# Second weight matrix laid by output quarters, its raw blocks in the slots of the gate weight ring

## The edit

The matrix `w2t` keeps its place, but its columns are laid by quarters of the output channels: the quarter j is one run of 8,192 elements per partition, where before each of 32 row groups held all 1,024 channels. `output` reads a half as two runs of 256 elements. The gate stage's other buffers (`y1B`, `v`, `gb`) move to the lower part of `w2t`, and the gate weight ring to its upper end, over the last quarters. Five more raw buffers `wq` lie over ten slots of the ring: three of them take blocks 2 to 4 when groups 151, 153 and 156 have ended, two take blocks 8 and 9 when groups 158 and 159 have. The sequence of buffers is given by a table; ring buffers are used until block 23, the last eight blocks go through four buffers as before. The first block still waits for the last gate. The first two output tiles are computed tile by tile instead of half by half, and the loads are issued in another order.

```diff
--- before.py
+++ after.py
@@ -109,20 +109,17 @@
 F = fill_table()
 
 
-def halves_done(i, oh):
-
-    if i < 2:
-        return 1 + i + 2 * oh
-    return 2 * i + oh + 1
+
+
+
+W2_SEQ = [0, 1, 9, 10, 11, 4, 2, 3, 7, 8, 5, 6, 0, 1, 9, 10, 7, 8, 5, 6, 0, 1, 9, 10, 5, 6, 0, 1, 5, 6, 0, 1]
+W2_SLOT = [3, 5, 7, 9, 1]
 
 
 def w2_prev(i):
 
-    if i < 7:
-        return None
-    if i < 16:
-        return i - 7
-    return i - 4
+    before = [k for k in range(i) if W2_SEQ[k] == W2_SEQ[i]]
+    return before[-1] if before else None
 
 
 def build_nc():
@@ -192,7 +189,7 @@
         s_e = [sem(f"s_e_{i}") for i in range(3)]
         s_w1s = [sem(f"s_w1s_{i}") for i in range(3)]
         s_w1u = sem("s_w1u")
-        s_w2s = [sem(f"s_w2s_{i}") for i in range(7)]
+        s_w2s = [sem(f"s_w2s_{i}") for i in range(12)]
         s_w2u = sem("s_w2u")
         s_hmm = sem("s_hmm")
         s_gel = sem("s_gel")
@@ -213,10 +210,11 @@
         xs = [at(f"xs{i}", 18688 + 4096 * i, [128, D], F32) for i in range(4)]
         xnb = [at(f"xnb{i}", 35072 + 2048 * i, [128, D], BF16) for i in range(2)]
         w2t = at("w2t", 65536, [128, 32 * D], BF16)
-        wb = [at(f"wb{i}", 65536 + 2048 * i, [128, D], BF16) for i in range(NW)]
-        y1B = at("y1B", 88064, [128, KO * WB], BF16)
-        v = [at(f"v{i}", 105472 + 4352 * i, [128, WB], F32) for i in range(2)]
-        gb = [at(f"gb{i}", 114176 + 8352 * i, [128, 2 * GW], F32) for i in range(2)]
+        y1B = at("y1B", 65536, [128, KO * WB], BF16)
+        v = [at(f"v{i}", 82944 + 4352 * i, [128, WB], F32) for i in range(2)]
+        gb = [at(f"gb{i}", 91648 + 8352 * i, [128, 2 * GW], F32) for i in range(2)]
+        wb = [at(f"wb{i}", 108544 + 2048 * i, [128, D], BF16) for i in range(NW)]
+        wq = [at(f"wq{i}", 108544 + 2048 * W2_SLOT[i], [128, D], F32) for i in range(5)]
         acc = [at(f"acc{i}", 139136 + 4160 * i, [128, 1040], F32) for i in range(2)]
         h = at("h", 131072, [128, 32 * 512], BF16)
         HX = [at(f"HX{i}", 147456 + 4096 * i, [128, D], F32) for i in range(4)]
@@ -262,14 +260,11 @@
                 return 4 if j % 2 == 0 else 2
             return RING[(2 * (j - 5) + 1) % 3]
 
-        W2BUF = [S[1], S[2], HX[0], HX[1], HX[2], an[0], an[1]]
-
-        def w2_buf(i):
-            return i % 7 if i < 14 else (0, 1, 5, 6)[(i - 14) % 4]
+        W2BUF = [S[1], S[2], HX[0], HX[1], HX[2], an[0], an[1]] + wq
 
         def w2_count(i):
 
-            return sum(1 for k in range(i + 1) if w2_buf(k) == w2_buf(i))
+            return W2_SEQ[:i + 1].count(W2_SEQ[i])
 
         def tbank(f):
             return 1 if f >= F["acc", 15, 0] else f % 2
@@ -354,13 +349,17 @@
                     e.wait_ge(s_x1[0], 32)
                     e.wait_ge(s_y2, 4)
                 elif i < 5:
-                    e.wait_ge(s_w1u, (31, 32, 30)[i - 2])
-                elif i < 7:
+                    e.wait_ge(s_gmm, (172, 174, 177)[i - 2])
+                elif i < 8:
+                    e.wait_ge(s_w1u, (30, 31, 32)[i - 5])
+                elif i < 10:
+                    e.wait_ge(s_gmm, (179, 180)[i - 8])
+                elif i < 12:
                     e.wait_ge(s_st[0], 128)
                     e.wait_ge(s_st[1], 128)
                 else:
                     e.wait_ge(s_w2u, w2_prev(i) + 1)
-                b = w2_buf(i)
+                b = W2_SEQ[i]
                 e.dma_start(W2BUF[b][:, :], w2_d.ap()[i, :, :]).then_inc(s_w2s[b], 16)
 
             def load_xr(i):
@@ -434,26 +433,32 @@
                 if g == 150:
                     store_x1(3)
                 if g == 153:
+                    load_w2(2)
                     load_ca(4)
                     load_cx(4)
-            load_w1(29)
-            load_w1(30)
-            load_w1(31)
-            load_w2(4)
-            load_w2(2)
-            load_w2(3)
+                    load_w1(29)
+                    load_w1(30)
+                if g == 155:
+                    load_w2(3)
+                    load_w1(31)
+                if g == 157:
+                    load_w2(4)
+            for i in range(5, 8):
+                load_w2(i)
             load_e(5)
+            load_w2(8)
+            load_w2(9)
             store_an(15)
-            for i in range(5, 14):
+            for i in range(10, 15):
                 load_w2(i)
             load_e(6)
-            for i in range(14, 18):
-                load_w2(i)
+            load_w2(15)
+            load_w2(16)
             store_x1(4)
-            for i in range(18, 22):
+            for i in range(17, 21):
                 load_w2(i)
             load_e(7)
-            for i in range(22, 32):
+            for i in range(21, 32):
                 load_w2(i)
             load_ca(5)
             load_xr(0)
@@ -752,7 +757,7 @@
                         e.wait_ge(s_gel, 32 * b + ko + 1)
                     t = e.matmul(Op[i % 2][:, oh * 512:(oh + 1) * 512],
                                  h[:, ko * 512 + sub * 128:ko * 512 + (sub + 1) * 128],
-                                 w2t[:, ko * D + oh * 512:ko * D + (oh + 1) * 512],
+                                 _ap(w2t, oh * 16384 + ko * 256, [[32 * D, 128], [8192, 2], [1, 256]]),
                                  start=(ko == 0), stop=(ko == 31))
                 t.then_inc(s_omm, 1)
 
@@ -762,15 +767,10 @@
                     fill_acc(15, 0)
                 if mg == 4:
                     fill_acc(15, 1)
-            for oh in range(2):
-                output(0, 0, oh)
-                output(0, 1, oh)
-            for sub in range(2, 4):
-                output(0, sub, 0)
-                output(0, sub, 1)
-            for b in range(1, 4):
-                for mg in range(32):
-                    hidden(b, mg)
+            for b in range(4):
+                if b:
+                    for mg in range(32):
+                        hidden(b, mg)
                 for sub in range(4):
                     output(b, sub, 0)
                     output(b, sub, 1)
@@ -912,11 +912,13 @@
                     e.wait_ge(s_add, adds(79))
                 if qt == 0:
                     e.wait_ge(s_e[(0, 1, 0, 2)[j]], (48, 48, 64, 16)[j])
-                b = w2_buf(i)
+                    if j >= 2:
+                        e.wait_ge(s_w2u, i)
+                b = W2_SEQ[i]
                 e.wait_ge(s_w2s[b], 16 * w2_count(i))
                 row = (S[0], HX[3], S[0], S[4])[j]
                 c = qt * 16 + 9 + 2 * j
-                e.scalar_tensor_tensor(_ap(w2t, qt * D + j * 256, [[32 * D, 128], [8 * D, 4], [1, 256]]),
+                e.scalar_tensor_tensor(_ap(w2t, j * 8192 + qt * 256, [[32 * D, 128], [2048, 4], [1, 256]]),
                                        _ap(row, 0, [[D, 128], [256, 4], [1, 256]]), oddT[:, c:c + 1],
                                        _ap(W2BUF[b], 0, [[D, 128], [256, 4], [1, 256]]),
                                        MUL, ADD).then_inc(s_w2u, 1)
@@ -929,7 +931,7 @@
                     e.wait_ge(s_b2, 16)
                 for oh in range(2):
                     c = slice(oh * 512, (oh + 1) * 512)
-                    e.wait_ge(s_omm, halves_done(i, oh))
+                    e.wait_ge(s_omm, 2 * i + oh + 1)
                     e.tensor_tensor(p[:, c], p[:, c], S[0][:, c], ADD).then_inc(s_ob, 1)
                     e.wait_ge(s_ob, 2 * i + oh + 1)
                     t = e.bn_stats(bb[:, oh * 6:oh * 6 + 6], p[:, c])
@@ -1189,7 +1191,7 @@
                 if m == 0:
                     e.wait_ge(s_b1, 16)
                 if b == 0 and mg >= 16:
-                    e.wait_ge(s_w2u, (10, 11, 12, 16)[mg // 4 - 4])
+                    e.wait_ge(s_w2u, (7, 8, 8, 16)[mg // 4 - 4])
                 e.wait_ge(s_hmm, m + 1)
                 e.activation(h[:, mg * 512:(mg + 1) * 512], Hp[m % 3][:, :], AF.Gelu,
                              bias=b1c[:, mg:mg + 1]).then_inc(s_gel, 1)
```

## What the kernel has to compute

```python
# x: (2, 8192, 1024); gate_W: (9*1024, 1024); value_W: (1024, 1024); W1: (4096, 1024); W2: (1024, 4096)
def attn(x):
    v = einsum('bld,ed->ble', x, value_W)
    stacked = stack([v] + [roll(v, -s, axis=1) for s in (-32, -16, -4, -1, 1, 4, 16, 32)], axis=2)
    gates = sigmoid(einsum('bld,ed->ble', x, gate_W)).reshape(B, L, 9, D)
    return layernorm(sum(stacked * gates, axis=2)) * gamma + beta
def ffn(x):
    lt = x[:, 1:17, :]; even = lt[:, ::2, :]; odd = lt[:, 1::2, :]
    m1 = (even[:, :4, :, None] * odd[:, :4, None, :]).reshape(B, H, D)
    m2 = (even[:, 4:, :, None] * odd[:, 4:, None, :]).reshape(B, D, H)
    h = gelu(x @ W1.T + scale * einsum('bsd,bhd->bsh', x, m1) + b1)
    return h @ W2.T + scale * einsum('bsh,boh->bso', h, m2) + b2
x = x + layernorm(attn(layernorm(x)))
x = x + layernorm(ffn(layernorm(x)))
```

## Baseline

| What | Value |
|---|---|
| Time, median of 3 runs | 1099.39 us (1092.54 to 1112.84) |
| Profiled execution, its own time / span of its slowest core | 1094.11 us / 1092.5 us |
| Spans of the 8 cores | 1080.7 to 1092.5 us |
| TensorE matmul busy | 1043.2 us (95%) |
| VectorE busy | 639.9 us (59%) |
| ScalarE busy | 348.9 us (32%) |
| GpSimd busy | 256.4 us (23%) |
| Output matmuls (L753) | 1,024, 223.7 us busy, 9.8 us idle before them |
| Hidden matmuls (L739) | 1,024, 226.2 us busy, 3.9 us idle before them |
| Last chain, by engine | PE 78%, DMA 8%, DVE 7%, issue 3% |

### Its profile

How to read it: one execution, slowest core, us unless ns; L and a number is a source line. 1 busy time by engine, 2 the same in 40 slices (tenths; PEclk the granted TensorE clock), 3 DMA queues, 4 the chain that set the end, 5 groups by cost and what they waited for, 6 DMA issues and landing times.

```text
span 1092.5 us, 15705 instructions; the slowest of 8 cores (1080.7 to 1092.5 us)
## 1 busy us (share of the span) xinstructions
PE 1043.2 (95%) x5536; PEld 540.4 (49%) x5536; DVE 639.9 (59%) x693; ACT 348.9 (32%) x448; POOL 256.4 (23%) x433
## 2 busy tenths in 40 slices
PE   3999999999999999999999999888999999999996
PEld 1566666666664444444444444333444444444442
DVE  2756556656655888888868976665543455320032
ACT  3633333333333343333333333012430243024200
POOL 4431223212211333243514021121321132110011
PEclk9999999999999999999999999988999999999998
DMA  9398677765587699997996579555342234210012
GB/s 217 95 198 133 119 114 102 105 98 91 80 107 138 119 155 184 223 168 195 192 241 158 169 270 286 197 154 168 107 140 90 85 106 116 69 72 25 1 58 77
DMA packets 90428, 148.10 MB, mean 136 GB/s; under 512 B 31280, under 2 KB 47664, under 8 KB 90352
## 3 DMA queue, kind: packets, MB, share of 16 engines
q1 hardware_dynamic: 41968, 98.86, 28.8%
q0 software_dynamic: 23040, 41.95, 26.9%
q10 hardware_dynamic: 25344, 6.29, 4.1%
HBM read 157.43 MB, written 25.30 MB: 167 GB/s over the span
## 4 chain that ended last, share of the span: by engine, by line
PE 78%; DMA 8%; DVE 7%; issue 3%; POOL 2%; ACT 1%; SPq 0%; DVEq 0%; POOLq 0%; ACTq 0%
PE G L699 43%; PE Hp L739 16%; PE Op L753 15%; PE G L681 2%; DMA an<-w 2%; DMA y2T<-Sb 2%; DMA HX<-w 1%; DMA xs<-xin 1%; PE T L649 1%; DVE gb L838 1%; DVE w2t L919 1%; DVE bnb L785 1%; DVE bnb L786 1%; DVE acc L847 1%; DMA S<-w 1%
## 5 line engine op out<-in xcount | busy, mean ns | idle before, releaser
L699 PE MATMUL G<-y1B,wb 128*128 128x512 bf16 (+2 forms) x1344 | 280.3, 370 | 1.6 <-ACT gb L1147 1.6
L699 PE MATMUL G<-y1A,wb 128*128 128x347 bf16 (+1 forms) x1680 | 254.8, 313 | 0.1
L753 PE MATMUL Op<-w2t,h 128*128 128x512 bf16 x1024 | 223.7, 381 | 9.8 <-DVE S L946 9.7
L739 PE MATMUL Hp<-y2T,w1t 128*128 128x512 bf16 x1024 | 226.2, 384 | 3.9 <-DMA y2T<-Sb 3.9
L699 PEld LDWEIGHTS G<-y1A,wb 128*128 128x128 bf16 x1680 | 163.5, 97 | 89.5 <-issue 0.3
L699 PEld LDWEIGHTS G<-y1B,wb 128*128 128x128 bf16 x1344 | 131.1, 98 | 146.8 <-issue 2.0
L838 DVE TENSOR_TENSOR gb<-gb,v 128x2048 f32<-128x2048 f32 x60 | 137.4, 2290 | 100.8 <-ACT gb L1144 79.2
L753 PEld LDWEIGHTS Op<-w2t,h 128*128 128x128 bf16 x1024 | 100.3, 98 | 132.5 <-issue 13.3
L739 PEld LDWEIGHTS Hp<-y2T,w1t 128*128 128x128 bf16 x1024 | 101.2, 99 | 127.7 <-issue 9.9
L847 DVE TENSOR_TENSOR acc<-acc,gb 128x1024 f32<-128x1024 f32 (+1 forms) x120 | 147.9, 1233 | 16.6 <-DVE gb L838 5.5
L531 POOL DMA_DIRECT2D wb<-wg x160 | 87.5, 548 | 296.8 <-PE G L699 283.3
(11 more groups left out here) (81 smaller groups left out, 601.5 us busy)
## 6 DMA issues: line engine op xcount, KB each, us to landing
wb<-wg POOLq DMA_DIRECT2D x160, 256.0 KB, 6.8
HX<-w SPq DMA_DIRECT2D x38, 512.0 KB, 8.2
xs<-xin SPq DMA_DIRECT2D x17, 512.0 KB, 6.0
an_d<-an SPq DMA_DIRECT2D x16, 512.0 KB, 6.7
S<-xo SPq DMA_DIRECT2D x16, 512.0 KB, 4.6
S<-an_d SPq DMA_DIRECT2D x16, 512.0 KB, 4.4
x_d<-S SPq DMA_DIRECT2D x16, 512.0 KB, 3.2
S<-x_d SPq DMA_DIRECT2D x16, 512.0 KB, 3.2
```

The lines of the kernel that those rows point to most:

```text
L699: t = e.matmul(G[g % 2][:, b * 512:b * 512 + n], wb[g % NW][:, ko * 128:(ko + 1) * 128], src[:, ko * w + c:ko * w + c + n], start=(ko == 0 ...
L739: t = e.matmul(Hp[m % 3][:, :], w1t[:, ko * H + mg * 128:ko * H + (mg + 1) * 128], y2T[b % 2][:, ko * 512:(ko + 1) * 512], start=(ko == 0) ...
L753: t = e.matmul(Op[i % 2][:, oh * 512:(oh + 1) * 512], h[:, ko * 512 + sub * 128:ko * 512 + (sub + 1) * 128], w2t[:, ko * D + oh * 512:ko * ...
```

## Expected

TensorE was taken as full except for 13.6 us of waits behind the second weight matrix, whose blocks DMA holds back. A last-block shift of about 8 us was to take the profiled 1094 us to about 1087, range 1079 to 1099.

## Measured

Run time went down by 0.51%.

| | Kernel before | Changed kernel |
|---|---|---|
| Median time | 1095.33 us (15 runs) | 1089.59 us (15 runs) |
| Ratio | | 0.9949, 95% interval 0.9937 to 0.9962 |
| Span of the slowest core, profiled execution | 1092.5 us (core 5) | 1087.8 us (core 5) |
| Mean of the spans of the 8 cores | 1087.1 us | 1081.8 us |

The changed kernel is faster by 0.51%, 5.6 us at the median of before. Now and then an execution of any of these kernels runs slower, with a lower granted clock on the cores of one die; the ratios, and the means over executions further down, leave these out.

What follows compares the result with a forecast made beforehand.

Steps and rivals of the forecast that it cites:

- DMA as the limit: Second weight matrix's loads: DMA holds the blocks back; VectorE work, 1.28 us a block, doesn't become less, but fits.
- few free buffers: DMA at 632 to 640 us: only 149 GB/s at a share of 0.51, because few buffers are free.
- The shift: End of the second weight matrix's last block: about 8 us earlier, from 691.7 to no earlier than about 682 to 684.
- 8.7 us less: Load queue from 636 us: 22 blocks and 3 other transfers instead of some 27 and 3, at 1.74 us each.
- the second stop: SyncE queue at the last broadcast row: waits for a buffer ScalarE reads at 658.65 to 659.9; gives part back.
- The forecast's floor for the end: Last block: twelve transfers follow the SyncE queue's stop, 21 us, so it can't end before about 682 to 684.
- The three waits of 13.6 us: TensorE behind the second weight matrix: 8.32, 1.41 and 3.85 us, shrinking in sum by the shift.
- a new one of 1.35 us for the last block: New output order needs all blocks after one half, at 684.8: at most 1 or 2 us, hidden before VectorE's chain.
- The strongest way to slower: Output matmuls reading weights as two runs: 219 to 235 ns each would cost 16 us against 8 gained, about 1102 us.

## Looking back

### Why the prediction was right, and which term was mis-sized

**Main cause of the outcome: right.** The forecast said that TensorE's waits behind the second weight matrix hang on the end of its last block, that DMA holds the blocks back, and that five more buffers bring that end forward. Measured, the last block ends 67.9 us after the first hidden matmul instead of 72.9 (means of the 8 cores), and the second token block's hidden matmuls begin at 126.3 us instead of 130.0. The kernel takes 1089.6 us against 1095.3 (ratio 0.9949, 0.9937 to 0.9962); 1087 was forecast. With the five ring buffers taken away and the quarter layout, the moved buffers and the new order of outputs kept, the last block ends at 73.5 us and the ratio to the kernel before is 1.0013 (0.9997 to 1.0028). So the gain comes from raw blocks that arrive earlier, and layout and order bring none by themselves.

**DMA as the limit: right, and shown.** With blocks 10 to 31 fetched by half (the rest of each buffer old data) the same number of loads, waits and VectorE instructions ran, and the last block ended at 62.0 us, the second token block began at 120.2 and the ratio fell to 0.9917 (0.9894 to 0.9940). The bytes are what was waited for, not the number of buffers in turn. Over the phase of those loads DMA moved 274 to 285 GB/s on every core of the changed kernel. The Trainium skill, HBM Reference, "Specifications (TRN2)", gives each core of a pair some 358 GB/s of the shared memory; the traces agree as a ceiling for the mean (346 and 348 GB/s over four and six microseconds before, 357 over six after) and lie below it over the phase; single cores of the kernel before went past it for a moment (405 and 417 GB/s over four microseconds).

**Why DMA was half idle at first: not for the reason given.** The forecast put DMA's share of 0.51 from 632 to 640 us down to few free buffers. With five more of them the share there was still 0.56. Before, on the slowest core, two buffers had been free since 628.5 us, but their next loads were issued at 636.8, behind two loads that wait until the last attention store has landed: the queue of SyncE stood, not the buffers. What the ring buffers brought came ahead of that stop. Counted from 30 us ahead of the first hidden matmul, DMA had moved 7.84 MB per core instead of 6.16 by 8 us behind it.

**The shift: mis-sized, 8 us forecast, 5.0 measured.** The forecast counted from the moment at which the loads that wait for the last attention store are issued, and held that moment fixed. Its count was good: from there to the end of the last block it forecast 8.7 us less, and the traces show 56.7 us before and 47.8 after, 8.9 less (1.9 us for each of 30 and of 25 transfers, where it had 1.74). But the moment itself came 3.9 us later, at 20.1 us instead of 16.2: the store was issued 1.5 us later, as VectorE ended the first matrix later on some cores, and landed in 5.9 us instead of 3.5, beside loads that the ring buffers had let in. 8.9 less 3.9 is 5.0. The delay of the first matrix alone isn't to blame: with three of the early blocks loaded behind it the store was issued at 12.5 us, as before, and took 7.1 us to land. In bytes: the changed kernel was 1.98 MB per core ahead at 16 us, but 1.43 MB at 24 us, and that is worth 5 us at 280 GB/s.

**What the two stops of the queue cost: about 1 us, less than the traces show.** The traces of the changed kernel show two stops of SyncE's queue, one until that store has landed and one, named by the forecast, until ScalarE has read the buffer of the last broadcast row. With three blocks issued past the first stop, DMA's share there rose from 0.50 to 1.08 on one core, yet the last block ended at 67.5 us; with three blocks issued past the second, at 66.5 us; with both, at 65.6 us and the second token block 1.8 us earlier than in the changed kernel. The three ratios to the kernel before, 0.9960, 0.9961 and 0.9959 with intervals of 0.0015 to 0.0023 to each side, show none of that. So the forecast's reason for not reaching the full 8.7 us, the second stop, is 1.4 us at the last block (2.0 us at the second token block) in one trace, of which 0.9 us were there before the moved load acts, and nothing in the ratios. The forecast's floor for the end was too low as well: on the slowest core the row's load was issued at 657.8 us and the last block ended at 684.6, 26.8 us for twelve transfers (eleven blocks and the row itself) that it had at 21. Nor is it the delay of the first matrix: with three early blocks moved behind it the first matrix ended 1.0 us earlier on the mean, and the last block at 67.6 us (ratio 0.9953). The spans of all executions decide more than one trace can: averaged over the 8 cores and 9 to 14 executions they are 1081.3 us with the first stop passed, 1081.8 with the second and 1081.2 with both, against 1082.5 in the changed kernel (standard errors 0.3 to 0.5). So passing both brings 1.3 us on the mean core, with an error of 0.5. The ratios of the slowest core's time, whose intervals are 3 to 5 us wide, can't resolve that; whether it reaches the slowest core stays open.

**From the shift to the time.** The forecast let the whole shift reach the second token block. Of 5.0 us, 4.2 reach the start of VectorE's next chain, because the tile that it needs is loaded 3.4 us behind the last block instead of 2.6, and 3.7 reach TensorE. The three waits of 13.6 us on the slowest core became 9.4 us, with a new one of 1.35 us for the last block, which the forecast had at 1 or 2 us and off the path. Of the 5.3 us between the mean spans of the two traces, 0.6 lie ahead of the first hidden matmul and 1.0 behind the start of the second token block. With the ring buffers taken away that last stretch was as short as in the changed kernel (341.9 and 341.8 us, 342.8 before), though that kernel gained nothing, so it isn't theirs. Over all executions the mean span fell by 4.9 us (1087.4 to 1082.5). The forecast took 7 us off the time and 5.6 were measured; that these are so near, when the shift was forecast at 8 us and 3.7 reached TensorE, is in part luck.

**The danger on the other side: it didn't come.** The strongest way to slower was that a matmul whose weights' columns lie in two separate runs might take longer. The 1,024 output matmuls took 223.6 us, 381 ns each on the mean, against 223.7 us and 381 ns before.

### What to carry to other kernels

More prefetch buffers for a stage that DMA bounds are worth the bytes that they bring forward, and no more: count the bytes that DMA can move ahead of the stage in time in which it idled, divide them by its rate inside the stage, and look whether the early loads push back something that the stage itself begins with (here a store that landed in 5.9 us instead of 3.5). When DMA idles, look first at what its queue stands at: here it was one load that waits, with free buffers for the loads behind it. But a hole in DMA's work is worth little by itself: filling one by reordering the queue moved a share from 0.50 to 1.08 and the mean span by about 1 us of 1082. And when a last block bounds several waits downstream, reordering their consumers only moves the wait: without the ring buffers the new order of outputs put one of 6.84 us ahead of the first tile's second half on one core, and the kernel gained nothing. Last, judge a gain of 1 us by the spans of many executions and not by one trace.

### What was not expected of the hardware

Some of TensorE's short waits cost more than their idle time. Windows of core 5 of the changed kernel, right behind the wait of 3.73 us and later, and right behind that of 4.16 us:

```profile
709.00:713.00 4.00, 3.65 (x11) 1.41 (x12) 3.72 (x5) 0.00 (x0) 0.00 (x0) 0.59 0.53 101
713.00:726.00 13.00, 11.75 (x55) 5.13 (x53) 8.60 (x15) 2.42 (x2) 4.61 (x12) 1.00 0.59 196
...
744.00:748.00 4.00, 3.57 (x9) 1.31 (x10) 3.52 (x8) 0.00 (x0) 0.86 (x2) 0.50 0.71 180
```

The granted clock behind the second of these waits is 0.50 for four microseconds, the lower of the two levels (1.2 against 2.4 GHz); behind the first it is 0.59 on the mean, so mostly that level, and 1.00 afterwards. The third tile's 64 matmuls took 15.40 us, the fourth tile's 13.97, so a wait of 3.73 us cost 1.43 us more. The wait of 1.54 us ahead of the fourth tile cost nothing beyond itself.

The extra cost doesn't shrink with the wait. Before, a wait of 8.32 us was followed by 64 matmuls of 15.54 us, so more than halving it saved only 0.14 us of this. On core 0 of the changed kernel a wait of 2.98 us still cost 1.69 us more (the granted clock was 0.50 from 720 to 722 us), and one of 1.21 us nothing:

```profile
701.49 13.97 PE L758 MATMUL Op<-w2t,h 128*128 128x512 bf16 x64 [1.21 <-DVE S L948]
718.44 15.66 PE L758 MATMUL Op<-w2t,h 128*128 128x512 bf16 x64 [2.98 <-DVE S L948]
```
